# Dense products of an attention and expert kernel written as four column tiles of 32

## What was changed

A helper, `product`, writes a product as several, each with up to `width` columns of the weights and its own range of output partitions. The width is 32 for shared up and down products, for q, k and v products of all but the first sequences, and for the turning of the maxima from the fourth step on; for expert down and up products it is 32 except in units with an attention transpose (15), in the first seven, in those that begin sequences 1 to 5 (5), and in the last one. The other 100 units are narrow.

```diff
--- before.py
+++ after.py
@@ -37,6 +37,7 @@
 UNITS = B * SLICES
 STEPS = B * NQ
 COPIES = 4
+COL = 32
 ROWS = COPIES * HD
 MAX_PARTS = 3
 TILES = TT * QUAD
@@ -1045,6 +1046,20 @@
 
         @block.tensor
         def _(pe):
+            def whole(u):
+
+                b, n, kt, q = u // SLICES, u % SLICES, u % TT, u // TT
+                att = kt == ATT_KT and q and q % PAIR == 0
+                return att or u < FIRST_LAG or (b + 2 < B and n == X_UNIT) or u == UNITS - 1
+
+            def product(to, at, weights, moving, width, start=True, stop=True, **how):
+
+                m = weights.shape[-1]
+                for c in range(0, m, width):
+                    n = min(width, m - c)
+                    last = nc.tensor.matmul(to[c:c + n, at], weights[:, c:c + n], moving, start=start, stop=stop, **how)
+                return last
+
             def bank_free(kind, i):
 
                 at = RING_AT[kind, i] - UP_RING
@@ -1086,8 +1101,7 @@
                 pe.wait_ge(xnT_ready, i + 1)
                 if i > 1:
                     bank_free("qk", 2 * i + w)
-                m = nc.tensor.matmul(proj_b(i, w)[:, at], (wq, wk)[w][:], xnT[:, i * T + at.start:i * T + at.stop],
-                                     start=True, stop=True)
+                m = product(proj_b(i, w), at, (wq, wk)[w], xnT[:, i * T + at.start:i * T + at.stop], COL if i > 2 else P)
                 if at.stop == T:
                     m.then_inc(proj_ready, 1)
 
@@ -1123,14 +1137,13 @@
                 to = ring_b("v", made)
                 for t in range(HT):
                     at = i * T + (k * HT + t) * P
-                    m = nc.tensor.matmul(to[:, t * (D + NE):(t + 1) * (D + NE)], xnT[:, at:at + P], wvg[:],
-                                         start=True, stop=True)
+                    m = product(to, slice(t * (D + NE), (t + 1) * (D + NE)), xnT[:, at:at + P], wvg[:], COL if i > 1 else P)
                 m.then_inc(v_done, 1)
 
             def shared_up(b, i):
                 bank_free("sh", b * NSH + i)
-                nc.tensor.matmul(ring_b("sh", b * NSH + i)[:], sup[:, i * P:(i + 1) * P], xnT[:, b * T:(b + 1) * T],
-                                 start=True, stop=True).then_inc(sh_done, 1)
+                product(ring_b("sh", b * NSH + i), slice(0, T), sup[:, i * P:(i + 1) * P],
+                        xnT[:, b * T:(b + 1) * T], COL).then_inc(sh_done, 1)
 
             def gate_transpose(b):
                 pe.wait_ge(gates_ready, b + 1)
@@ -1146,8 +1159,8 @@
                 if s:
                     bank_free("max", s)
                 to = ring_b("max", s) if s else up_b
-                nc.tensor.matmul(to[0:MAX_PARTS * TILES, 0:P], n_parts[:].rearrange("p k c -> p (k c)"),
-                                 ident_b[:], start=True, stop=True).then_inc(m_turned, 1)
+                product(to, slice(0, P), n_parts[:].rearrange("p k c -> p (k c)"), ident_b[:],
+                        COL if s > 2 else P).then_inc(m_turned, 1)
 
             def att_transpose(q):
                 pe.wait_ge(att_ready, q + 1)
@@ -1215,13 +1228,13 @@
                                          probs[:, u % 2, h, :], start=kt == 0 and first, stop=kt == TT - 1 and second)
                 m.then_inc(pv_done, 1)
 
-            def down_slice(src, weights, first, end):
+            def down_slice(src, weights, first, end, width):
                 for t in range(TT):
-                    m = nc.tensor.matmul(acc_b[:, t * P:(t + 1) * P], src[:, t * P:(t + 1) * P], weights,
-                                         start=first and t == 0, stop=end, skip_group_check=True)
+                    at = slice(t * P, (t + 1) * P)
+                    m = product(acc_b, at, src[:, at], weights, width, first and t == 0, end, skip_group_check=True)
                 return m
 
-            def expert_down(u):
+            def expert_down(u, width=P):
                 b, n = u // SLICES, u % SLICES
                 if u < UNITS - 1:
                     pe.wait_ge(g_ready, u + 1)
@@ -1232,17 +1245,17 @@
                 if u == 0:
                     pe.wait_ge(sh_relu, NSH)
                 src = g[:, u % 2, :] if u < UNITS - 1 else low_part[:, 1, :]
-                down_slice(src, dn[:, n, :], n == 0, n == SLICES - 1).then_inc(down_done, 1)
+                down_slice(src, dn[:, n, :], n == 0, n == SLICES - 1, width).then_inc(down_done, 1)
 
             def shared_down(b, i):
                 pe.wait_ge(sh_ready, b * NSH + i + 1)
-                down_slice(sh[:, i, :], sdn[:, i, :], False, False).then_inc(shdown_done, 1)
-
-            def expert_up(u):
+                down_slice(sh[:, i, :], sdn[:, i, :], False, False, COL).then_inc(shdown_done, 1)
+
+            def expert_up(u, width=P):
                 b, n = u // SLICES, u % SLICES
                 bank_free("up", u)
-                nc.tensor.matmul(ring_b("up", u)[:], up[:, n * P:(n + 1) * P], xnT[:, b * T:(b + 1) * T],
-                                 start=True, stop=True).then_inc(up_done, 1)
+                product(ring_b("up", u), slice(0, T), up[:, n * P:(n + 1) * P],
+                        xnT[:, b * T:(b + 1) * T], width).then_inc(up_done, 1)
 
             def beside(kind, i, at=slice(0, T)):
 
@@ -1342,13 +1355,14 @@
                     pe.wait_ge(up_ld, NUP * 16)
                 if u == FIRST_LAG:
                     pe.wait_ge(dn_ld, NDN * 16)
+                width = P if whole(u) else COL
                 for e in DOWN_AT[u]:
-                    expert_down(e)
+                    expert_down(e, width)
                 if u == FIRST_LAG:
                     for i in range(NSH):
                         shared_down(0, i)
                 if u < UNITS - 1:
-                    expert_up(u)
+                    expert_up(u, width)
             pv(UNITS - 1)
 
             for u in range(UNITS - LAG, UNITS - 1):
```

## What the kernel has to compute

```python
def reference(x, Wq, Wk, Wv, gate_w, e_bias, up_w, down_w, shared_up_w, shared_down_w):
    xn = _layernorm(x)
    return x + attention(xn) + experts(xn)

# attention(x): q, k, v are x @ W.T, split into 16 heads; q and k are turned by rope
scores = jnp.einsum('bhqd,bhkd->bhqk', q, k) / np.sqrt(HEAD_DIM)
weights = jax.nn.softmax(scores, axis=-1)
out = jnp.einsum('bhqk,bhkd->bhqd', weights, v)

# experts(x): combine[t, e] is the weight of expert e for token t, zero beyond the top 6
h = _relu2(jnp.einsum('th,eih->tei', x, up_w))
h = h * combine[:, :, None]
moe_out = jnp.einsum('tei,ehi->th', h, down_w)
shared = _relu2(x @ shared_up_w.T) @ shared_down_w.T
return moe_out + shared
```

## Where the time went without the edit

| | |
|---|---|
| median of 3 runs | 623.29 us |
| profiled execution | 623.36 us, span 621.5 us |
| instructions | 12282 |
| PE busy | 614.8 us, 99% |
| PEld busy | 293.4 us, 47% |
| DVE, ACT, POOL busy | 69%, 66%, 69% |
| granted TensorE clock | 1.00 of full speed |
| chain that ended last | PE 93%, DVE 4%, DMA 1%, POOL 1% |
| down products (L1220) on the chain | 22% |
| pv (L1214) on the chain | 20% |
| up products (L1244) on the chain | 17% (10% and 7% by bank) |

### One profiled run, no edit

One profiled execution on the slowest core, in us unless ns is written; L12 is line 12 of the kernel. 1 busy time (PEld: TensorE's weight loads), 2 busy tenths in 40 slices (PEclk: granted clock), 3 DMA queues, 4 the chain that ended last, 5 costly groups with the idle time before them and its releaser, 6 DMA issues.

```text
span 621.5 us, 12282 instructions
## 1 busy us (share of the span) xinstructions
PE 614.8 (99%) x4326; PEld 293.4 (47%) x4326; DVE 426.5 (69%) x1058; ACT 412.3 (66%) x803; POOL 426.1 (69%) x512
## 2 busy tenths in 40 slices
PE   9999999999999999999999999999999999999997
PEld 7433555444544445444444444444444454444443
DVE  7888864867758776677867777577766867666402
ACT  3578667767666676666666676666767665666664
POOL 5851477667886778767787677867766766667663
PEclk9999999999999999999999999999999999999999
DMA  5186743535456244743427464362546533343430
GB/s 147 42 249 168 162 115 89 197 89 154 108 143 174 54 125 107 238 104 100 109 72 220 102 154 108 73 206 64 137 108 189 153 82 93 74 100 69 104 69 17
DMA packets 51997, 75.68 MB, mean 122 GB/s; under 512 B 5984, under 2 KB 19168, under 8 KB 51936
## 3 DMA queue, kind: packets, MB, share of 16 engines
q1 hardware_dynamic: 51916, 74.90, 45.3%
q10 hardware_dynamic: 20, 0.00, 0.0%
HBM read 56.14 MB, written 18.35 MB: 120 GB/s over the span
## 4 chain that ended last, share of the span: by engine, by line
PE 93%; DVE 4%; DMA 1%; POOL 1%; SPq 1%; issue 0%; ACT 0%; DVEq 0%; POOLq 0%
PE acc L1220 22%; PE pv L1214 20%; PE st L1244 10%; PE st L1184 8%; PE upb L1244 7%; PE sc L1173 5%; PE upb L1184 4%; PE st L1189 3%; DVE nmax L929 3%; PE st L1132 2%; PE upb L1189 1%; PE st L1089 1%; PE sc L1105 1%; PE st L1126 1%; PE st L1156 1%; PE upb L1132 1%
## 5 line engine op out<-in xcount | busy, mean ns | idle before, releaser
L929 DVE TENSOR_REDUCE nmax<-sc 128x1 f32<-128x512 f32 x512 | 328.4, 685 | 153.5 <-PE sc L1173 141.9
L699 ACT ACTIVATE probs<-st 128x512 f32<-128x512 f32 x359 | 202.8, 595 | 29.0 <-PE st L1189 17.8
L557 POOL TENSOR_TENSOR gated<-gate_at,relu 128x512 f32<-128x512 f32 x111 | 141.9, 1279 | 111.7 <-ACT relu L704 108.7
L561 POOL TENSOR_TENSOR g<-gated,relu 128x512 f32<-128x512 f32 x111 | 141.0, 1270 | 16.2 <-POOL gated L557 0.4
L1189 PE MATMUL st<-stacks 32*128 32x512 f32 x359 | 148.7, 578 | 0.0
L1220 PE MATMUL acc<-dn,g 128*128 128x128 f32 x1016 | 137.8, 279 | 0.0
L1214 PE MATMUL pv<-probs,v_aug 128*32 128x512 f32 x1024 | 136.4, 605 | 0.1
L1220 PEld LDWEIGHTS acc<-dn,g 128*128 128x128 f32 x1016 | 125.1, 191 | 19.8 <-issue 17.6
L1173 PE MATMUL sc<-stacks 32*128 32x512 f32 x512 | 132.1, 493 | 1.3 <-DVE nmax L929 0.7
L699 ACT ACTIVATE probs<-upb 128x512 f32<-128x512 f32 x153 | 91.0, 595 | 20.8 <-PE st L1189 17.5
L1184 PE MATMUL st<-m_rows,ones 3*128 3x512 bf16 x359 | 99.3, 384 | 0.2 <-ACT sh L681 0.2
(11 more groups left out here) (188 smaller groups left out, 586.3 us busy)
## 6 DMA issues: line engine op xcount, KB each, us to landing
gate_at<-gate_rows SPq DMA_DIRECT2D x62, 512.0 KB, 6.2
stacks<-q_stack SPq DMA_DIRECT2D x30, 256.0 KB, 6.7
stacks<-k_stack SPq DMA_DIRECT2D x30, 256.0 KB, 6.7
q_stack<-qk_parts SPq DMA_DIRECT2D x28, 256.0 KB, 6.4
k_stack<-qk_parts SPq DMA_DIRECT2D x28, 256.0 KB, 5.5
x_res<-in_x SPq DMA_DIRECT2D x8, 256.0 KB, 7.7
out<-y SPq DMA_DIRECT2D x8, 256.0 KB, 7.2
m_rows<-m_parts SPq DMA_DIRECT2D x95, 4.0 KB
```

Source lines behind the costliest of these rows:

```text
L557: nc.gpsimd.tensor_tensor(gated[:, u % 2, :], gate_at[:, group % RING, u % GATES, :], relu[:, u % RELUS, :], ALU.mult).then_inc(gated_read ...
L561: nc.gpsimd.tensor_tensor(g[:, u % 2, :], gated[:, u % 2, :], relu[:, u % RELUS, :], ALU.mult).then_inc(g_ready, 1)
L699: nc.scalar.activation(probs[:, u % 2, h, :], ring_b("st", u * QUAD + h)[:], ACT.Exp).then_inc(probs_ready, 1)
L929: nc.vector.tensor_reduce(out=nmax[:, s % 2, at:at + 1], in_=sc_b[tile % SC_BANKS][:], op=ALU.max, axis=AXX, negate=True).then_inc(s_read, 1)
```

## Expected

The prediction took TensorE to bound the kernel: 623.3 us less 8 us for down and up products and 1.5 us for turning the maxima gave 613.8 us, range 608 to 626; shared products were not in the sum.

## Timing with the edit

The edit saved 1.7% of the run time.

The changed kernel takes 613.16 us, the median of 4 runs (612.17 to 613.97), beside 623.44 us for the kernel before (623.09 to 623.78): a ratio of 0.9833, 95% interval 0.9821 to 0.9845. The forecast was 613.8 us.

A forecast was written before the change was run, and what follows sets the result against it.

The forecast's parts named there:

- TensorE bounds the kernel and a microsecond in its queue is one of the time: Whole kernel: TensorE busy 99% of the span, other engines near 70%, so a microsecond saved in its queue shortens the time equally.
- The columns streamed stay the same and small instructions are fed in time: Column tiles: each streams the columns the whole product streamed, and four times as many small instructions should still be fed in time.
- The feared other side: Narrow downs: tiles waiting for their loads, or slow feeding of 64 instructions, add 0.2 us each, about 640 us; slower: chance 0.23.
- Down and up together save 0.08 us in each of 100 narrow units, 8 us: Expert down plus up: as one block they pay entry and exit of 0.14 us once, not 0.22 us: 8 us less.
- The eight 128-column loads gated the matmuls inside a down: Inside a down: eight 128-column weight loads gate its short matmuls; ending this was the reason given for the 0.08 us saving.
- The turn gives back 0.05 us, 1.5 us in all: Turning the maxima, 0.17 us: in the tiling of the down behind it, saves some 0.05 us in about 30 units.
- Shared products under 1 us: Shared products in column tiles: they add a saving of under 1 us.

## Review

### Why the prediction was right in its total and wrong in its parts

The main cause of the gain is that PE (TensorE) changes its tiling, the rows x columns in which a product uses its array, less often and at less cost. Each change costs a stop ahead of it and a first weight load that is not hidden: with one change added between two products, the first held the queue 0.11 us longer and the second 0.10 us. About half of the 10.3 us comes from one place: the turning of the maxima, which stood as a tiling of its own between a couple and a down, now has the tiling of the down. With that turn alone put back to one product of 48 columns the kernel took 617.93 us, 4.8 us more than the changed kernel's 613.16. The other half is read from the traces, and no run takes it back alone. It comes from first loads of 32 columns in place of 128 behind a couple or a turn (a down took 0.90 us in place of 0.99, a shared up 0.88 for 0.96, a half of v 0.57 for 0.65), less 1.9 us that the up products and 0.7 us that the gate transposes gave back. With tiles of 64 columns these steps lay between (0.92 us for the down).

- *TensorE bounds the kernel and a microsecond in its queue is one of the time*: held. PE was 99% busy before and after, its start-to-start times fell by 9.2 us and the span by 9.3.
- *The columns streamed stay the same and small instructions are fed in time*: held but for one place. 32 loads and 32 matmuls of a down went through in 0.87 us, and once in the profiled execution the queue stood still for 1.02 us inside a down. The feared other side (a down 0.2 us longer, 640 us) did not come from feeding. It came, by chance at 640.46 us, in a kernel whose downs change tiling after their first quarter.
- *Down and up together save 0.08 us in each of 100 narrow units, 8 us*: this is the step that failed. It is right where the expert down stands behind a couple or a turn, in 42 units (in the median 1.95 us for down and up before, 1.87 after). But in 44 of the 100 a shared up, q, k, v product or a gate transpose stands between couple and down, and in 14 a shared down; the expert down had taken 0.89 us there already, since that work had paid for the entry. Over the trace expert downs saved 4.9 us, with the one pause set apart, and expert ups lost 1.9: some 3 us, not 8.
- *The eight 128-column loads gated the matmuls inside a down*: nearly nothing. A down behind a down went from 0.90 to 0.87 us. What a down lost was its entry: its first load started with its matmul, while those of the second down and of the up started 0.10 and 0.11 us ahead.
- *The turn gives back 0.05 us, 1.5 us in all*: mis-sized by three. It went from 0.17 to 0.02 us, 4.2 us over the trace. The turn written in column tiles with all else whole gained nothing (623.0 beside 623.3 us), so it is not the turn's own cost that fell; and the turn widened to 128 columns between whole products, with no new column tile, brought 3.5 us (619.83 beside 623.34).
- *Shared products under 1 us*: shared up, q, k and v products saved 2.7 us together and shared downs 1.4: 4.1 us, and the sum had left them out.

Two terms too small made up for one too large. That 613.8 met 613.16 so closely is luck.

The price of a change is best seen where one was added. With the up product whole behind a down in column tiles the kernel took 632.71 us: the down held the queue 0.11 us longer and the up 0.08 us (0.10 beside a whole up with no change ahead), 0.2 us for each of 100 units and 19.6 us in all. The Trainium skill, TensorEngine Tiling, section "Key Properties", says that changing the tiling mode, as against the tile, drains the engine; the traces agree, with 0.11 us more ahead of the change. The Trainium skill, TensorE: Matmul & The Clock Gate, section "LDWEIGHTS (loading the stationary operand)", has a load take its number of columns divided by 1.2 in ns, so 128 against 32 columns would be an estimated 80 ns; the loads themselves differ by 82 ns in the median (192 and 110 ns), and the entry differed by 0.08 to 0.10 us; with 64 columns (0.92 us for a down) it lay between.

What stays open: why an up in four tiles holds the queue about 0.02 us longer than a whole one; what the pause of 1.02 us was; and whether the 20 later units that were left whole because of transposes are better so, which wasn't tried. About the pause the runs show only this. The instruction queue q8 moved 64 packets in the changed kernel's profile and 34 in the one of the kernel before. A pause stood at the same place, for 0.64 us, in the profile of the kernel with the turn alone put back (19818 instructions), and none in that of the kernel with tiles of 64 (14794). A late fetch of instructions would fit and is not shown.

### What to carry to other kernels

List TensorE's queue by tiling (rows x columns of the weights in the profile's rows) and count the changes: a change between products of 128 rows, with a load of 128 columns behind it, cost about 0.2 us here, half ahead of the change and half in a first load that was not hidden. Give a small product the tiling of its neighbour, by splitting it or even by padding its weights, and convert neighbours together or not at all: with half of a block converted the kernel took 632.71 or 640.46 us, with the whole block 613.16 and with none 623.3. Where a change has to be, let the product behind it begin with a load of few columns.

### What the runs showed of the hardware

A product of 48 columns behaved like a tiling of 64: 0.01 us ahead of a down in tiles of 64, and 0.17 us ahead of one in tiles of 32 and ahead of a whole one alike. The fp32 transposes of the gates show as `128*32` in the rows but behaved like the whole array: ahead of a whole down four of them took 0.45 us, ahead of a down in column tiles 0.54 us, in tiles of 32 and of 64. And four times the instructions did not make a down slower: 64 of them passed in 0.87 us, 14 ns each (870 / 64), where 16 had taken 0.89. Only the one pause of 1.02 us speaks against more instructions.
